# Causal mask of the row maxima: from TensorE matmuls to fused VectorE operations

**Profiler page.** The page is one execution under the profiler, slowest core; times in us unless marked ns, Lnnn a source line. Parts: engine busy times, 40 slices in busy tenths (PEclk is TensorE's granted clock), DMA queues, the critical chain, the costliest instruction groups (busy, mean ns, idle before and its releaser), DMA issues.

```text
span 3291.2 us, 57978 instructions
## 1 busy us (share of the span) xinstructions
PE 2934.4 (89%) x19182; PEld 1991.7 (61%) x19182; DVE 1651.8 (50%) x3002; ACT 1012.2 (31%) x989; POOL 829.5 (25%) x770
## 2 busy tenths in 40 slices
PE   6998999988789999997988999999788889999978
PEld 5774445684776544467577644447658764444765
DVE  4465666241646666624164666561425556655142
ACT  2213333314211333431421234342242123434223
POOL 4321111315232111121523211113142321111314
PEclk9999999999998899998999999999899989999989
DMA  4242211136533112114644311111573432111157
GB/s 136 84 126 58 50 39 35 47 111 225 184 114 121 38 38 49 25 53 129 230 156 126 108 45 44 37 26 53 172 244 104 134 94 51 38 37 26 64 167 253
DMA packets 192950, 318.38 MB, mean 97 GB/s; under 512 B 18960, under 2 KB 102928, under 8 KB 192208
## 3 DMA queue, kind: packets, MB, share of 16 engines
q1 hardware_dynamic: 171408, 241.29, 24.9%
q0 software_dynamic: 21312, 74.20, 6.7%
HBM read 205.32 MB, written 110.10 MB: 96 GB/s over the span
## 4 chain that ended last, share of the span: by engine, by line
PE 75%; DVE 9%; issue 6%; DMA 4%; ACT 3%; POOL 1%; SPq 1%; DVEq 1%; POOLq 0%; ACTq 0%
PE ps L1121 17%; PE ps L1060 12%; PE ps L1168 11%; PE ps L1042 10%; PE ps L1101 9%; PE ps L1205 4%; PE ps L1215 4%; ACT work L642 3%; PE ps L1065 3%; PE ps L997 2%; PE ps L1028 2%; DVE mx L853 1%; DVE work L841 1%; PE ps L976 1%; DVE x_lo L794 1%
## 5 line engine op out<-in xcount | busy, mean ns | idle before, releaser
L853 DVE TENSOR_REDUCE mx<-ps 128x1 f32<-128x512 f32 (+3 forms) x1216 | 787.8, 661 | 593.8 <-PE ps L1065 428.0
L642 ACT ACTIVATE work<-ps 128x2048 f32<-128x2048 f32 (+3 forms) x384 | 557.1, 1451 | 931.2 <-PE ps L1101 931.2
L1060 PE MATMUL ps<-kst,ring 96*128 96x512 f32 (+3 forms) x1536 | 538.7, 397 | 29.4 <-DMA kst<-qk_dram 18.3
L1060 PEld LDWEIGHTS ps<-kst,ring 96*128 96x128 f32 x1536 | 277.3, 195 | 457.5 <-DVE mx L853 332.6
L1101 PE MATMUL ps<-ring,kst 98*128 98x512 f32 (+3 forms) x1536 | 416.2, 373 | 103.0 <-ACT work L642 93.7
L1042 PE MATMUL ps<-x_hi,ring 128*128 128x512 f32 x1280 | 410.6, 402 | 20.3 <-POOL attn L474 19.8
L494 POOL TENSOR_SCALAR_AFFINE_SELECT work<-work 128x512 f32<-128x512 f32 x256 | 162.7, 635 | 933.0 <-ACT work L642 933.0
L1168 PE MATMUL ps<-ring,x_hi 128*128 128x256 f32 x2048 | 374.3, 284 | 0.0
L1101 PEld LDWEIGHTS ps<-ring,kst 98*128 98x128 f32 x1536 | 258.0, 198 | 184.2 <-ACT work L642 135.4
L1121 PE MATMUL ps<-work,vg 128*32 128x512 f32 (+3 forms) x3072 | 350.0, 529 | 4.9 <-DVE attn L889 4.9
L1121 PE MATMUL ps<-work,ones 128*32 128x512 f32 (+3 forms) x3072 | 336.8, 511 | 0.0
(11 more groups left out here) (104 smaller groups left out, 3145.9 us busy)
## 6 DMA issues: line engine op xcount, KB each, us to landing
raw<-chunks_dram SPq DMA_DIRECT2D x118, 512.0 KB, 3.9
ring<-qk_dram SPq DMA_DIRECT2D x192, 256.0 KB, 4.2
qk_dram<-r_hi SPq DMA_DIRECT2D x80, 256.0 KB, 2.0
qk_dram<-attn SPq DMA_DIRECT2D x80, 256.0 KB, 2.6
y_dram<-x_hi SPq DMA_DIRECT2D x32, 512.0 KB, 3.3
y_dram<-x_lo SPq DMA_DIRECT2D x32, 512.0 KB, 4.6
x_hi<-z_dram SPq DMA_DIRECT2D x16, 1024.0 KB, 9.2
out_dram<-h SPq DMA_DIRECT2D x32, 512.0 KB, 6.9
```

The source lines that it names most:

```text
L642: act.activation(work[:, n % 3, :, 0:w], ps[:, 0:GQ, 0:w], ACT.Exp, scale=SCALE).then_inc(e_set, 1)
L853: v.tensor_reduce(out=mx[:, u, j:j + heads, qt, kh], in_=bank[:, 0:heads * w].rearrange("p (j n) -> p j n", j=heads), axis=AX_X, op=ALU.ma ...
L1060: last = mm_(bank[:, w * j:w * j + w], ring[0:96, 4 * u + j0 + j, P * qt:P * qt + P], kst[0:96, u, H * kh:H * kh + w], start=True, stop=True)
```

**Timings so far.**

| | before |
|---|---|
| time, median of 3 runs (lowest, highest) | 3295.65 us (3284.61, 3302.49) |
| profiled execution | span 3291.2 us |
| TensorE busy | 2934.4 us, 89% |
| VectorE busy | 1651.8 us, 50% |
| ScalarE busy | 1012.2 us, 31% |
| GpSimd busy | 829.5 us, 25% |
| chain that ended last, by engine | PE 75%, DVE 9%, issue 6%, DMA 4%, ACT 3% |

**Reference program.**

```python
q = rope((x @ Wq.T).reshape(b, s, 32, 32).transpose(0, 2, 1, 3))
k = rope((x @ Wk.T).reshape(b, s, 8, 32).transpose(0, 2, 1, 3))    # each k head serves 4 q heads
logits = einsum('bhqd,bhkd->bhqk', q, k) / sqrt(32)
logits = where(causal, logits, finfo.min)
attn = softmax(logits, axis=-1)         # subtracts each row's maximum
out = einsum('bhqk,bhkd->bhqd', attn, v) @ Wo.T
```

**Change tried.** The causal mask, a triangle of 0 and a large negative number, was added to the last 128 columns of each diagonal block by one matmul a head (identity times mask, accumulated in PSUM), and one reduction took the maxima of the whole piece. Now the mask is a 512-column tile in SBUF, zero except for its last 128 columns. For a diagonal piece VectorE runs one fused operation a head, which adds the mask's last `w` columns, writes the sum back to the bank and accumulates the maximum. Pieces below the diagonal keep the plain reduction. The order of the pieces is unchanged.

```diff
--- before.py
+++ after.py
@@ -145,8 +145,8 @@
         a_own = sb("a_own", [P, 2, 3 * R], F32R)
         rcol = sb("rcol", [P, H // HD, 1])
         ident = sb("ident", [P, P])
-        ident_r = sb("ident_r", [P, P], F32R)
-        causal = sb("causal", [P, P], F32R)
+        causal = sb("causal", [P, H])
+
         ones = sb("ones", [P, HD])
         stats = sb("stats", [P, T, 2, 6])
         mv = sb("mv", [P, T, 2])
@@ -409,18 +409,14 @@
             pool.sem_inc(p_lo, 2)
             pool.sem_inc(o_lo, 2)
             pool.memset(ident[:], 0.0).then_inc(consts, 1)
-            scratch = attn[:, 0, 0:P]
-            pool.memset(scratch, 0.0).then_inc(consts, 1)
+            pool.memset(causal[:], 0.0).then_inc(consts, 1)
             pool.memset(ones[:], 1.0).then_inc(consts, 1)
             pool.wait_ge(consts, 3)
             pool.affine_select(out=ident[:], in_=ident[:], compare_op=ALU.not_equal, fill=1.0, base=0,
                                pattern=[[-1, P]], channel_multiplier=1).then_inc(consts, 1)
-            pool.affine_select(out=scratch, in_=scratch, compare_op=ALU.is_ge, fill=NEG, base=0,
+            pool.affine_select(out=causal[:, H - P:H], in_=causal[:, H - P:H], compare_op=ALU.is_ge, fill=NEG, base=0,
                                pattern=[[-1, P]], channel_multiplier=1).then_inc(consts, 1)
             pool.wait_ge(consts, 5)
-            pool.tensor_copy(ident_r[:], ident[:]).then_inc(consts, 1)
-            pool.tensor_copy(causal[:], scratch).then_inc(consts, 1)
-            pool.wait_ge(consts, 7)
             pool.wait_ge(idx_ok, 1)
 
             def gate(s, value):
@@ -725,6 +721,7 @@
 
 
             dve.wait_ge(loaded, 3 * 16)
+            dve.wait_ge(consts, 5)
             link(v.memset(mx[:], NEG))
             link(v.tensor_tensor(idx_raw[:, 1, :], idx_raw[:, 1, :], idx_raw[:, 0, :], ALU.mult))
             link(v.tensor_tensor(idx_raw[:, 2, :], idx_raw[:, 2, :], idx_raw[:, 0, :], ALU.mult))
@@ -850,8 +847,14 @@
                         _, qt, kh, w, j, heads = USES[k]
                         n = before(k)
                         gate(mx_ps, gi * NPIECE + n + 1)
-                        v.tensor_reduce(out=mx[:, u, j:j + heads, qt, kh], in_=bank[:, 0:heads * w].rearrange("p (j n) -> p j n", j=heads),
-                                        axis=AX_X, op=ALU.max).then_inc(mx_rd, 1)
+                        if kh == qt // 4:
+                            for i in range(heads):
+                                ins = v.tensor_tensor_reduce(out=bank[:, w * i:w * i + w], in0=bank[:, w * i:w * i + w], in1=causal[:, H - w:H], scale=1.0,
+                                                             scalar=NEG, op0=ALU.add, op1=ALU.max,
+                                                             accum_out=mx[:, u, j + i, qt, kh:kh + 1])
+                        else:
+                            ins = v.tensor_reduce(out=mx[:, u, j, qt, kh:kh + 1], in_=bank[:, 0:w], axis=AX_X, op=ALU.max)
+                        ins.then_inc(mx_rd, 1)
                         if n in (FIRST - 1, NPIECE - 1):
                             x = int(n >= FIRST)
                             gate(mx_rd, gi * NUSE + k + 3)
@@ -961,7 +964,7 @@
                 pe.wait_ge(s, value)
                 pe.sem_inc(gate_pe, 1)
 
-            pe.wait_ge(consts, 7)
+            pe.wait_ge(consts, 5)
 
             def halves(lhs_hi, lhs_lo, rhs_hi, rhs_lo):
 
@@ -1059,10 +1062,6 @@
                         for j in range(heads):
                             last = mm_(bank[:, w * j:w * j + w], ring[0:96, 4 * u + j0 + j, P * qt:P * qt + P], kst[0:96, u, H * kh:H * kh + w],
                                        start=True, stop=True)
-                        if kh == qt // 4:
-
-                            for j in range(heads):
-                                last = mm_(bank[:, w * j + w - P:w * j + w], ident_r[:], causal[:], start=False, stop=True, skip_group_check=True)
                         last.then_inc(mx_ps, 1)
                     else:
                         x = USES[k][1]
```

**Estimate beforehand.** The prediction took TensorE to bound the attention loop, with VectorE following, a third of its time free. From 3295.65 us it took 100 for the matmuls and added 20 for ScalarE and 20 for VectorE: 3236 us, range 3180 to 3325.

**Outcome.** New time over old: 1.0053, so slower.

| | before | after |
|---|---|---|
| time, median of 6 runs each (lowest, highest) | 3291.86 us (3282.17, 3302.49) | 3304.31 us (3302.15, 3312.72) |
| ratio, 95% interval | | 1.0053 [1.0029, 1.0078] |
| profiled execution, span | 3291.2 us | 3302.9 us |
| granted TensorE clock, mean of the span (1.00 is 2.4 GHz, 0.50 is 1.2 GHz) | 0.946 | 0.925 |
| TensorE matmuls busy | 2934.4 us, x19182 | 2900.6 us, x18158 |

The account below looks back on a forecast made before the run.

Parts of the forecast that it names:

- TensorE sets the pace in attention: Attention loop of each batch row: TensorE busy 93.43 of 100 us, VectorE 62.27, so TensorE was taken as the bound.
- the matmuls' place in the chain: The 1,024 removed mask matmuls hold 3% of the span in the chain of waits: about 100 us saved on TensorE.
- less 20 for ScalarE: TensorE's gaps before score matmuls, waiting for exponentials: maxima fill some, so shortening them only lengthens the wait; 20 us given back.
- A fused operation costs what a two-operand operation or a reduction of its width costs: VectorE, diagonal pieces: about 1.05 ns a column plus 150 ns fixed; fused operations 499 us against 451 for replaced reductions.
- 48 were forecast: VectorE's added work in us from fused operations replacing reductions, expected to be carried mostly by its free time.
- The banks held longer: A four-head bank is held about 1.15 us instead of 0.69, with only two banks: TensorE waits, 20 us given back.
- The sum, 3236 us: Whole kernel: 3295.65 us, minus 100 saved on TensorE, plus 20 for ScalarE and 20 for VectorE.
- its idle third: VectorE's free time in the attention loop, busy 62.27 of 100 us, expected to carry most of the 48 us added.
- The way to the other side: VectorE: 300 ns more on each of 1,024 fused operations, over 350 us, stalls TensorE; near 3350 us; slower outcome 0.24.

**Why the prediction was wrong.**

The cause of the measured outcome: the fused operations made VectorE's loop body longer (397 instruction records instead of 313), and at each of its 8 jumps back VectorE now stops for about 4 us. With the loop written out, and nothing else changed, the kernel took 3246.5 us instead of 3304.3. These 58 us turned a gain of 1.4% into a loss of 0.5%. A body stretched to 389 records without any fused operation brought the same 8 stops and cost about 50 us. In every one of these stops a packet of instructions is loaded between the jump and the first instruction at its target.

The account, from the medians of two occasions: removing the matmuls alone gave -76 us (3291.2 to 3215.1); the fused operations without the stops gave back 31 (to 3246.5); the stops gave back 58 (to 3304.3).

Point by point:

- **TensorE sets the pace in attention and the matmuls' place in the chain is worth about 100 us, less 20 for ScalarE.** Right in the net: with the matmuls alone taken out the time fell by 76 us, against 80, so the matmuls' 3% of the chain (99 us) was a far better price than their 202.9 us of overlapping busy time. The split into 100 and 20 is not shown. The part sized as ScalarE's was 10 us as far as its wait shows it (93.7 to 104.0), and with 10 in place of 20 the net would have been 90.
- **A fused operation costs what a two-operand operation or a reduction of its width costs.** Nearly right: the pass took 705 and 569 ns at 512 and 384 columns against 688 and 554 for reductions. A read of the accumulator of 141 ns comes behind each and mostly overlaps. VectorE's busy time rose by 67.5 us where 48 were forecast.
- **The banks held longer cost TensorE 20 us.** Too low, if not by much: without the stops the fused operations cost 31 us. There TensorE's matmuls waited 15.6 us for the fused operations and 2.3 for the reductions that are left, against 14.7 with the mask matmuls gone and plain reductions throughout, so waits of matmuls do not show where the 31 us went. The waits of its weight loads for VectorE rose from 346.5 us to 379.0 (198.4 and 180.6). That fits, but was not tested.
- **The sum, 3236 us.** The step that failed is that it ended there, with VectorE's added work priced as execution time alone and absorbed by its idle third. More instructions in the loop body also made the jump back cost a stop, and the sum had no term for that. The term is 58 us. Without the stops the kernel took 3246.5 us, 10 us from the sum.
- **The way to the other side: a fused operation 300 ns dearer.** It named the wrong mechanism. Nothing was 300 ns dearer, and VectorE was still idle in 40% of the attention stage after the change. The working was off as well: 350 us more would not have used up its idle time, which was 632 of the 1,488 us of attention before the change. That the measured 3304 us lies between the forecast and the 3350 us of this way does not speak for it.

What is shown of the stop is its place (the jump back), its length (4.0 to 4.4 us of idle time), that it goes when the jump goes, and that it comes with a longer body of plain instructions. The trace also shows what happens in it. After the change a packet of 8,192 bytes starts on the instruction queue q14 1.6 to 1.8 us after each of the 8 jumps and takes 0.5 us, and the first instruction at the target follows 3.7 to 3.9 us after the jump. Before the change no packet starts on that queue in the 6 us after any of the 8 jumps. So VectorE waits for its own instructions. That q14 serves VectorE is inferred from these times, as the trace does not name a queue's engine. The counts of packets agree: before the change, after it, and after it with the loop written out:

```profile
q14 instruction: 108, 0.88, 0.1%
q14 instruction: 156, 1.28, 0.1%
q14 instruction: 140, 1.15, 0.1%
```

Written out, the changed program is longer and still loads 16 packets fewer, two for each jump that is gone. The same edit on the kernel before, where these jumps loaded nothing, raised the count from 108 to 128.

The trace of the kernel before already held this price. VectorE's loop over the four sequences jumps back 3 times over 2,147 instruction records, and there 4.6, 5.2 and 5.2 us pass from the jump to its target, with a packet on q14 in each. A reader who had looked there would have had reason to ask which other loop comes near such a length.

The Trainium skill, page "Runtime: NRT & Kernel Launch", section "Instruction fetch mechanics", says that instructions are prefetched in sequence, in blocks of 256, and that a taken branch to a target outside the current two blocks waits for a fetch. The traces agree in direction: 313 records stayed free of stops, 389 did not, and a packet is loaded in each stop. By that figure two blocks are 512 instructions, and the bodies that stopped have 389 to 465 records, so by these traces a body shorter than two blocks can stop as well. Where exactly between 313 and 389 records the limit lies, and how it depends on where the body starts, was not tried.

The 58 us divide as follows in the profiled executions, whose spans are 3302.9 us with the stops and 3244.4 us without, 58.5 us apart. The same 18,158 matmuls were busy for 2900.6 and 2863.2 us, so 37 us are matmuls that ran more slowly, and 21 us are TensorE standing still. The slower running goes with the clock. After the stop that was looked at TensorE ran about 13 us at 1.2 GHz (granted clock 0.78 and 0.54 in two tens of us, 1.00 and 1.00 in the same tens with the loop written out). The mean granted clock was 0.920 to 0.927 in all six runs of the changed kernel, and 0.939 to 0.942 in all four with its loop written out. The low clock is no sign of the stop by itself: with the matmuls gone and no such stop, two of the tens of us in the first sequence's attention also fell to 0.50, and the mean of the profiled run was 0.941.

**What to carry to other kernels.**

When a change adds instructions to an engine's loop, count the instructions between two jumps as well as their time: an engine with a third of its time free can still stop everyone, because the stop comes at one point and is longer than its partners' buffers last. After the change, look in each engine's waits for idle time with no releaser, with a count that equals a number of jumps back. The list can fall short: with the mask added by both engines it had five of the eight stops, and the other three were put down to a matmul. The time from the jump's own record to the next one, and the instruction packets near it, show them all. Written out, such a loop is a one-line test of the cause, and here it was also the cure: the changed kernel then ran 1.4% faster than the kernel before.

**What the runs showed of the hardware.**

- A jump back on VectorE over a body of 389 to 465 instruction records cost a wait of 4.0 to 4.4 us, at every jump, with an instruction packet loaded in it. Over 313 records the target followed after 0.23 to 0.29 us and no packet was loaded. Over 2,147 records, in the kernel before, it took 4.6 to 5.2 us.
- The fused add-and-maximum is two instructions: 705, 569, 453 and 323 ns for 512, 384, 256 and 128 columns, reading and writing PSUM, and a 141 ns read of the accumulator. The Trainium skill, page "VectorE: DVE Perf Modes", section "Two Vector instructions with no wait between them", also counts an operation that writes out its accumulator as two; the trace agrees, with 1,024 reads for 1,024 passes.
- A stop of 4 us on VectorE, which is busy for 60% of the attention stage, cost the program about 7 us (58 us in 8 stops): in the profiled executions 21 of 58 us as idle time of TensorE and 37 us as matmuls that ran more slowly, at a mean granted clock of 0.925 against 0.939.
